# Attention: query and key weights laid out by dimension, bf16 parts copied to the stacks from SBUF to SBUF

## The chip, the cores and the metric

The kernel runs on one core of a Trainium2 chip. The metric is the time of one execution on the device, in microseconds (us), smaller is better. Before the change it is 1558.51 us, the median of three runs (1556.47 to 1564.34).

The core's engines run side by side and meet at semaphores: PE (TensorE: matrix products, written to the accumulator memory PSUM), DVE (VectorE), ACT (ScalarE), POOL (GpSimd) and SP, which computes nothing and issues DMAs. A DMA is carried out by up to 16 DMA engines, and adds to a semaphore when its data has landed.

## The reference

Eight blocks work on an activation of 8 batches x 256 tokens x 128 channels: a state space layer, a small mixture of experts, a long convolution, the same mixture again, then attention over tokens with rotary embedding (`at1` in the kernel), a transformer block with attention over the batch and a mixture of experts, attention over tokens with a mask (`at2`), and that transformer block again. The change touches `at1` and `at2` alone:

```
q, k, v = split(x @ w_qkv.T)                 # 16 heads of 8 channels
q, k = rope(q), rope(k)                      # at1; at2 has a bias on q and a mask instead
scores = einsum('bhqd,bhkd->bhqk', q, k) / sqrt(8)
attn   = softmax(scores)
out    = einsum('bhqk,bhkd->bhqd', attn, v) @ w_out.T + b_out
```

## The kernel before, in words

`attention` (line 1091) is written once and used for both layers. It goes over the 8 batches, and within a batch over 4 steps `j` of 4 heads each.

The scores need float32 accuracy, and the products run in bf16. So q and k of a batch are split into three bf16 parts each (`PARTS = 3`): POOL does that in `pool_parts` (L1451) into the tile `parts`, [128 channels, 3 parts, q or k, 256 tokens]. A score is then the sum over all nine pairs of a part of q and a part of k, and over the 8 channels of the head: 72 products. To get it from one matrix product, `q_stack` and `k_stack` hold 72 rows (partitions) x 16 heads x 256 tokens, with each part of q repeated against each part of k. Both stacks have two slots `r`, for the batch in work and the next.

The channel of a head must therefore come to lie along the partitions, and the heads along the free dimension, and in `parts` both lie along the partitions (channel = head x 8 + dimension). `sp_stacks` (L1467), run by SP, does that by a trip through DRAM: six DMAs of 64 KB write the parts to `scratch`, laid out by dimension (L1476); SP waits until all six have landed (semaphore `put`, L1477) and until PE has read the slot's old content (`st`, L1480); then three DMAs of 192 KB (one for each part of q, L1486) and one of 576 KB (k, L1487) read them back into the stacks, each part three times. Their source access patterns begin with a dimension of step 0 and count 3. They count up the semaphore `got`.

PE (`pe_step`, L1244) computes scores twice: with queries along the partitions for the maxima (`pe_sq`, L1179, in `at2` behind a product with the mask, L1174), and with keys along the partitions for the exponentials (`pe_st`, L1204); DVE takes the maxima (L1340), ACT the exponentials (L1417) and copies the maxima into the stack (L1401); `pe_pv` (L1216) multiplies by v. PE works a step ahead with `pe_sq`. So in the last step (j = 3) of a batch it needs the next batch's stacks, and waits there for `got` (L1252). In the same step it projects q and k of the batch after next (`pe_q`, `pe_k`, L1149); DVE takes them from PSUM (`dve_qk`, L1299), POOL splits them, SP moves them. A batch's stacks thus have from the end of one step j = 3 to the start of the next one to arrive.

The semaphore `put` guards `parts` as well: POOL (L1455) and, in `at2`, DVE (L1308) write a batch's parts only when the six DMAs of the batch before are done. Each engine runs its instructions in the order written; batches 1 to 6 are in a hardware loop (`Fori`) of two batches. SP writes out batches 0 and 1 and loops over the others.

At the start of a layer PE projects batch 0, then, when DVE has filled constant rows of `k_stack` (L1545) and taken q of batch 1, k of batch 1, and then waits for the stacks of batch 0 (L1514).

Of the kernel before, what the change touches and what calls it, by code (L numbers as in the profile page):

```python
# [37 lines left out]
HEADS, HD = 16, 8  # L38
# [1052 lines left out]
def attention(nc, m, name, dram, a, rope):  # L1091
# [9 lines left out]
    JS, GS = 4, HEADS // 4  # L1101
# [2 lines left out]
    STACK = PARTS * PARTS * HD  # L1104
    MAX_ROW = 96
    ROWS = MAX_ROW + PARTS * GS
    PUT, GOT = 16 * 2 * PARTS, 16 * (PARTS + 1)
    SCALE = float(HD) ** -0.5
    MASKED = not rope
    hidden = ~allowed_pairs()  # L1110
# [3 lines left out]
    with ExitStack() as own:  # L1114
        def sb(n, shape, dt=F32):
# [16 lines left out]
        rs = sb("rsum", [P, KT, GS])  # L1132
        on = sb("o", [P, 2, KT, DIM])
        ont = sb("o_t", [P, SEQ])
        k = sems(nc, own, "part sel zr vz bias xb qp kp vp qd kd p1 p2 pt put got v sq mx ms mtp mtc st ex pv oc to rs nm tu tc out xa",
                 f"{name}_")
        scratch = nc.dram_tensor(f"{name}_parts", (2, PARTS, HD, HEADS, SEQ), BF16, kind="Internal").ap()
        ps = m.ps
        SQ, ST, OB, MISC = (0, 1), (2, 4), 6, 7
        misc = ps[:, MISC, :]  # L1140
# [158 lines left out]
        def dve_qk(dve, b, n, read):  # L1299

            if not (isinstance(b, int) and b == 0):
                dve.wait_ge(k["pt"], b)
            if rope:
                nc.vector.tensor_tensor(t1[:, n, :], misc[:, 0:SEQ], a.cos[:], ALU.mult)
                nc.vector.tensor_tensor(t2[:, n, :], misc[:, SEQ:], a.sin[:], ALU.mult).then_inc(read, 1)
            else:
                if not (isinstance(b, int) and b == 0):
                    dve.wait_ge(k["put"], b * PUT)  # L1308
                for dst in (qk[:, n, :], parts[:, 0, n, :]):
                    if n == 0:  # L1310
# [155 lines left out]

        def sp_stacks(sp, b, r):  # L1467

            if isinstance(b, int) and b == 1:
                sp.wait_ge(k["got"], GOT)
            for c, ready in enumerate((k["p1"] if rope else k["kd"], k["p2"], k["pt"])):
                sp.wait_ge(ready, b + 1)
                for n in range(2):
                    sp.dma_start(scratch[n, c].rearrange("d h t -> h d t"), parts[:, c, n, :]).then_inc(k["put"], 16)  # L1476
            sp.wait_ge(k["put"], b * PUT + PUT)  # L1477
            if not (isinstance(b, int) and b <= 1):
                sp.wait_ge(k["put"], PUT)
                sp.wait_ge(k["st"], (b - 1) * JS * KT)  # L1480
            row = HEADS * SEQ
            k_part = bass.AP(scratch.tensor, scratch[1].offset, [[0, PARTS], [row, PARTS * HD], [1, row]])
            for c in range(PARTS):
                q_part = bass.AP(scratch.tensor, scratch[0, c].offset, [[0, PARTS], [row, HD], [1, row]])
                rows = slice(c * PARTS * HD, (c + 1) * PARTS * HD)
                sp.dma_start(q_stack[rows, r, :, :].rearrange("p h t -> p (h t)"), q_part).then_inc(k["got"], 16)  # L1486
            sp.dma_start(k_stack[0:STACK, r, :, :].rearrange("p h t -> p (h t)"), k_part).then_inc(k["got"], 16)  # L1487

        PAIRS = (BATCH - 2) // 2
        with nc.Block() as block:  # L1490
            @block.sync
            def _(sp):
                for stack in (q_stack, k_stack):
                    sp.dma_start(stack[STACK:MAX_ROW].bitcast(F32).rearrange("p r h t -> p (r h t)"),
                                 on_all_partitions(dram["zeros"], MAX_ROW - STACK)).then_inc(k["zr"], 16)
                sp_stacks(sp, 0, 0)
                sp_stacks(sp, 1, 1)
                with sp.Fori(0, PAIRS) as pair:
                    sp_stacks(sp, pair * 2 + 2, 0)
                    sp_stacks(sp, pair * 2 + 3, 1)  # L1500
# [779 lines left out]
def lay_out(inputs):  # L2280
# [6 lines left out]
    def rows(a):  # L2287
# [35 lines left out]
    inv = (np.float32(1) / np.power(np.float32(10000), half)).astype(np.float32)  # L2323
    angle = np.outer(inv, np.arange(SEQ, dtype=np.float32)).astype(np.float32)
    cos, sin = np.cos(angle), np.sin(angle)
    mask = np.where(allowed_pairs(), 0, NEG).astype(np.float32)
    same = np.arange(P) % PG
    d.update({
        "a1_wq1": wq[straight].T, "a1_wq2": wq[crossed].T, "a1_wk1": wk[straight].T, "a1_wk2": wk[crossed].T,
        "a1_wv": wv.T, "a1_wo": g["L1_attn_a_w_out"].T, "a1_bo": g["L1_attn_a_b_out"],  # L2330
        "a1_cos": np.tile(np.concatenate([cos, cos]), (HEADS, 1)),
        "a1_sin": np.tile(np.concatenate([-sin, sin]), (HEADS, 1)),
        "a2_wq": g["L1_attn_b_Wq"], "a2_wk": g["L1_attn_b_Wk"], "a2_wv": g["L1_attn_b_Wv"],
        "a2_wo": g["L1_attn_b_Wo"],
        "a2_bq": g["L1_attn_b_bq"].reshape(P, 1),
        "a2_bo": g["L1_attn_b_bo"],
        "a2_bv": g["L1_attn_b_bv"],
        "head_rows": (np.arange(P)[:, None] // MHD == np.arange(MH)[None, :]).astype(np.float32),
# [39 lines left out]
```

## Time and profile before

| | |
|---|---|
| median of three runs | 1558.51 us |
| the profiled execution | 1561.94 us |
| its span, first to last instruction | 1560.1 us |
| mean granted clock of TensorE | 0.807 |
| PE, DVE, ACT, POOL busy | 1027.6, 775.7, 650.0, 459.5 us |
| `at1`, from its first DMA to its last product | 465.5 to 757 us |
| `at2`, the same | 1027.6 to 1300 us |

The rows further down come from that one execution, and its times are microseconds from the start of the span. The difference of 1.8 us between the execution and its span lies outside the instructions. A granted clock of 1.00 is TensorE's upper level, 2.4 GHz, and 0.50 is 1.2 GHz; a stretch with a number between them had both.

### The profile page before, as it was taken

What the parts mean: (1) busy time and instruction counts of PE and PEld (TensorE: products, weight loads), DVE (VectorE), ACT (ScalarE), POOL (GpSimd) and SP (SyncE); (2) the same over time, 40 slices, a digit from 0 to 9 for tenths busy, and PEclk for the clock granted to TensorE, in tenths of its full rate; (3) what the DMA queues carried; (4) which work ended last, traced back from release to release, by engine and by line L of the source; (5) the groups of instructions that cost most, each with busy time, mean ns of one, the idle gap of its engine ahead of it and who ended that gap; (6) DMA issues with size and microseconds to landing.
All of it is one profiled execution on the core that took longest, in us unless ns stands there. A gap on an engine that the chain in (4) does not pass through costs nothing. (4 is left out here: it accounts for less than half of the span.)

```text
span 1560.1 us, 23518 instructions
## 1 busy us (share of the span) xinstructions
PE 1027.6 (66%) x7676; PEld 638.1 (41%) x7677; DVE 775.7 (50%) x1833; ACT 650.0 (42%) x1331; POOL 459.5 (29%) x439
## 2 busy tenths in 40 slices
PE   4799998775772865667676099028766775851990
PEld 2377676344451433343343055014434442430550
DVE  4778888124225654455365322555544553662224
ACT  4787783333330543345573022024443455730220
POOL 1078786222214111111123501540000101234015
PEclk9799999788785777777797599557888887965995
DMA  4412220800002111111200210111111110002001
GB/s 162 112 29 56 68 56 15 197 20 1 1 11 61 49 51 51 42 40 40 85 24 11 75 36 19 32 55 57 52 54 47 45 36 1 1 0 66 17 20 55
DMA packets 54770, 72.15 MB, mean 46 GB/s; under 512 B 4928, under 2 KB 45480, under 8 KB 51912
## 3 DMA queue, kind: packets, MB, share of 16 engines
q1 hardware_dynamic: 52648, 66.99, 14.5%
q0 software_dynamic: 2048, 4.20, 0.9%
q8 instruction: 44, 0.72, 0.2%
q14 instruction: 30, 0.25, 0.1%
HBM read 52.72 MB, written 14.22 MB: 43 GB/s over the span
## 5 line engine op out<-in xcount | busy, mean ns | idle before, releaser
L1340 DVE TENSOR_REDUCE at_max<-psum 128x2 f32<-128x512 f32 x256 | 164.7, 686 | 221.5 <-PE psum L1179 220.5
L1417 ACT ACTIVATE at_e<-psum 128x1024 f32<-128x1024 f32 x128 | 131.0, 1025 | 191.4 <-PE psum L1204 191.0
L466 POOL TENSOR_TENSOR h_state<-h_state,c_rows 128x1024 f32<-128x1024 f32 x64 | 150.4, 2372 | 83.6 <-DVE h_state L551 83.5
L551 DVE TENSOR_TENSOR_SCAN h_state<-decay,psum 128x1024 f32<-128x1024 f32 x64 | 142.8, 2273 | 31.1 <-PE psum L615 31.1
L1179 PE MATMUL psum<-at_k_stack,at_q_stack 72*128 72x256 bf16 x512 | 107.8, 322 | 60.9 <-DMA at_k_stack<-at_parts 58.4
L289 POOL TENSOR_TENSOR ln_rstd<-ln_var_eps,minus_half 128x4 f32<-128x4 f32 x52 | 53.3, 1026 | 306.5 <-DVE ln_var_eps L282 232.8
L615 PEld LDWEIGHTS psum<-b_diag,du_t 128*64 128x64 f32 x2048 | 114.6, 138 | 21.5 <-issue 18.3
L615 PE MATMUL psum<-b_diag,du_t 128*64 128x128 f32 x2048 | 118.7, 274 | 3.3 <-DVE h_state L551 3.1
L1401 ACT ACTIVATE at_q_stack<-psum 12x1024 bf16<-12x1024 bf16 x64 | 65.1, 1017 | 115.3 <-PE psum L1187 114.0
L356 PE MATMUL psum<-ident,x_norm 128*128 128x128 f32 x112 | 31.2, 434 | 106.4 <-ACT x_norm L311 106.4
L2009 ACT ACTIVATE ex_h<-psum 128x512 f32<-128x512 f32 x46 | 27.5, 597 | 170.8 <-PE psum L1954 170.8
L1216 PE MATMUL psum<-at_e,at_v 128*32 128x256 f32 x1024 | 85.4, 409 | 18.0 <-DVE at_o L1363 16.4
L1204 PE MATMUL psum<-at_q_stack,at_k_stack 108*128 108x256 bf16 x512 | 93.5, 314 | 1.9 <-ACT at_q_stack L1401 1.7
L311 ACT ACTIVATE x_norm<-x_res,ln_shift,ln_rstd 128x128 f32<-128x128 f32 x128 | 51.5, 481 | 101.2 <-POOL ln_shift L304 101.2
L747 ACT ACTIVATE b_diag<-ident,b_t 128x128 f32<-128x128 f32 x256 | 80.8, 387 | 21.1 <-PE psum L615 19.7
L1992 DVE COPY ex_x_tile_t<-psum 128x128 f32<-128x128 f32 x46 | 13.3, 292 | 151.5 <-PE psum L1945 151.5
L1179 PEld LDWEIGHTS psum<-at_k_stack,at_q_stack 72*128 72x128 bf16 x512 | 49.9, 113 | 94.0 <-issue 54.0
L1174 PE MATMUL psum<-a_mask_q,identb 128*128 128x112 bf16 (+1 forms) x128 | 37.2, 291 | 55.7 <-DMA at_k_stack<-at_parts 54.6
L1460 POOL TENSOR_TENSOR at_qk_parts<-at_qk,at_qk_parts 128x512 bf16<-128x512 f32 x16 | 18.8, 1176 | 184.2 <-DVE at_qk_parts L1313 183.5
L356 PEld LDWEIGHTS psum<-ident,x_norm 128*128 128x128 f32 x112 | 20.0, 217 | 116.4 <-ACT x_norm L311 116.4
L1204 PEld LDWEIGHTS psum<-at_q_stack,at_k_stack 108*128 108x128 bf16 x512 | 56.4, 113 | 21.6 <-issue 5.8
L629 PE MATMUL psum<-h_state,fold 128*64 128x512 f32 x256 | 61.6, 601 | 4.9 <-POOL h_state L466 4.4
(263 smaller groups left out, 2146.3 us busy)
## 6 DMA issues: line engine op xcount, KB each, us to landing
at_q_stack<-at_parts SPq DMA_DIRECT2D x48, 192.0 KB
at_k_stack<-at_parts SPq DMA_DIRECT2D x16, 576.0 KB
c_rows<-c_rows_scratch SPq DMA_DIRECT2D x32, 256.0 KB, 4.0
toeplitz<-kernel_scratch SPq DMA_DIRECT2D x8, 1024.0 KB, 10.8
at_parts<-at_qk_parts SPq DMA_DIRECT2D x96, 64.0 KB, 2.0
e_w<-in_m_w_dram SPq DMA_DIRECT2D x2, 2048.0 KB, 10.1
delta_twice<-delta SPq DMA_DIRECT2D x12, 256.0 KB, 4.8
sorted_out<-ex_o SPq DMA_DIRECT2D x46, 64.0 KB, 1.5
```

Source lines behind the costliest of these rows:

```text
L289: nc.gpsimd.tensor_tensor(m.rstd[:, tiles], m.ve[:, tiles], m.mhalf[:, tiles], ALU.pow).then_inc(power, 1)
L466: nc.gpsimd.tensor_tensor(hs[:, i % HSLOTS, :], hs[:, i % HSLOTS, :], ct[:, n % CSLOTS, :], ALU.mult).then_inc(s["ss_hc"], 1)
L551: nc.vector.tensor_tensor_scan(hs[:, i % HSLOTS, :], da[:, i % DSLOTS, :, :].rearrange("p b t -> p (b t)"), pair(2 * (i % 2)), 0.0, ALU.mu ...
L615: ins = nc.tensor.matmul(ps[j * HP:(j + 1) * HP, 2 * (i % 2) + t // GT, (t % GT) * P:(t % GT + 1) * P], dut[:, (n // NP) * HTILES + t, g * ...
L629: ins = nc.tensor.matmul(ps[r * HP:(r + 1) * HP, 4 + 2 * c + q, :], fold[:], hs[:, (2 * k + r) % HSLOTS, q * BANK:(q + 1) * BANK], start=( ...
L747: ins = nc.scalar.activation(diag[:, n % GSLOTS, j, t, :], m.ident[:], ACT.Copy, scale=bt[:, (n // NP) * HTILES + t, col:col + 1])
L1179: ins = nc.tensor.matmul(bank[:, c * SEQ:(c + 1) * SEQ], q_stack[0:STACK, r, h, qt * P:(qt + 1) * P], k_stack[0:STACK, r, h, :], start=(c ...
L1204: ins = nc.tensor.matmul(banks[:, g // 2, (g % 2) * SEQ:(g % 2 + 1) * SEQ], k_stack[:, r, h, i * P:(i + 1) * P], q_stack[:, r, h, :], star ...
L1216: ins = nc.tensor.matmul(o_psum[32 * g:32 * g + 32, :], v[:, r, i, 4 * j + g, :], e[:, j % 2, i, g, :], start=(i == 0), stop=(i == KT - 1) ...
L1340: nc.vector.tensor_reduce(mx[:, qt, 2 * pair:2 * pair + 2], ps[:, SQ[i % 2], :].rearrange("p (c t) -> p c t", c=2), AX.X, ALU.max).then_in ...
L1401: nc.scalar.activation(q_stack[MAX_ROW:ROWS, r, 4 * j:4 * j + GS, :], mtp.rearrange("p (a t) -> p a t", a=1).to_broadcast([PARTS * GS, GS, ...
L1417: nc.scalar.activation(e[:, j % 2, i, :, :].rearrange("p g t -> p (g t)"), ps[:, ST[i]:ST[i] + 2, :].rearrange("p a b -> p (a b)"), ACT.Ex ...
```

## The change

The columns of the q and k weights (and of the bias of q, and the rows of the rotary tables) are permuted on the host, so that channel = dimension x 16 + head in q and k: the 16 heads of one dimension lie on 16 neighbouring partitions of `parts`. `scratch` is gone, and so is `put`. For each part, `sp_stacks` copies the 128 partitions of q straight to 8 rows of `q_stack` (three rows apart, each 16 heads x 256 tokens), three times, and those of k in the same way to `k_stack`: 3 x 3 x 2 = 18 DMAs of 64 KB for a batch. The order of the 72 rows is another, the same for both stacks. The guard on `parts` is `got`, the guard on the slot's old content (`st`) stands ahead of the first DMA, and SP's loop over batches is written out.

```diff
-    PUT, GOT = 16 * 2 * PARTS, 16 * (PARTS + 1)
+    GOT = 16 * 2 * PARTS * PARTS
...
-                    dve.wait_ge(k["put"], b * PUT)
+                    dve.wait_ge(k["got"], b * GOT)
...
-                pool.wait_ge(k["put"], b * PUT)
+                pool.wait_ge(k["got"], b * GOT)
...
         def sp_stacks(sp, b, r):
-            if isinstance(b, int) and b == 1:
-                sp.wait_ge(k["got"], GOT)
+            if not (isinstance(b, int) and b <= 1):
+                sp.wait_ge(k["st"], (b - 1) * JS * KT)
+            rows = PARTS * HD
             for c, ready in enumerate((k["p1"] if rope else k["kd"], k["p2"], k["pt"])):
                 sp.wait_ge(ready, b + 1)
-                for n in range(2):
-                    sp.dma_start(scratch[n, c].rearrange("d h t -> h d t"), parts[:, c, n, :]).then_inc(k["put"], 16)
-            sp.wait_ge(k["put"], b * PUT + PUT)
-            if not (isinstance(b, int) and b <= 1):
-                sp.wait_ge(k["put"], PUT)
-                sp.wait_ge(k["st"], (b - 1) * JS * KT)
-            row = HEADS * SEQ
-            k_part = bass.AP(scratch.tensor, scratch[1].offset, [[0, PARTS], [row, PARTS * HD], [1, row]])
-            for c in range(PARTS):
-                q_part = bass.AP(scratch.tensor, scratch[0, c].offset, [[0, PARTS], [row, HD], [1, row]])
-                rows = slice(c * PARTS * HD, (c + 1) * PARTS * HD)
-                sp.dma_start(q_stack[rows, r, :, :].rearrange("p h t -> p (h t)"), q_part).then_inc(k["got"], 16)
-            sp.dma_start(k_stack[0:STACK, r, :, :].rearrange("p h t -> p (h t)"), k_part).then_inc(k["got"], 16)
+                for o in range(PARTS):
+                    sp.dma_start(q_stack[o * rows + c:(o + 1) * rows:PARTS, r, :, :], parts[:, c, 0, :])\
+                        .then_inc(k["got"], 16)
+                    sp.dma_start(k_stack[c * rows + o:(c + 1) * rows:PARTS, r, :, :], parts[:, c, 1, :])\
+                        .then_inc(k["got"], 16)
...
-                sp_stacks(sp, 0, 0)
-                sp_stacks(sp, 1, 1)
-                with sp.Fori(0, PAIRS) as pair:
-                    sp_stacks(sp, pair * 2 + 2, 0)
-                    sp_stacks(sp, pair * 2 + 3, 1)
+                for b in range(BATCH):
+                    sp_stacks(sp, b, b % 2)
...
+    by_dim = np.arange(DIM).reshape(HEADS, HD).T.reshape(-1)
...
-        "a1_wq1": wq[straight].T, "a1_wq2": wq[crossed].T, "a1_wk1": wk[straight].T, "a1_wk2": wk[crossed].T,
+        "a1_wq1": wq[straight][by_dim].T, "a1_wq2": wq[crossed][by_dim].T, "a1_wk1": wk[straight][by_dim].T,
+        "a1_wk2": wk[crossed][by_dim].T,
```

SP in `at1`, the DMAs of one batch in the loop, before (the shapes are those of the access patterns, outermost first; `p1`, `p2` and `pt` say that a part is ready; "..." stands for the second DMA of a part, the one for k):

```order
L1476 DMA at_parts<-at_qk_parts 16x8x256 [waits at1_p1]
...
L1476 DMA at_parts<-at_qk_parts 16x8x256 [waits at1_p2]
...
L1476 DMA at_parts<-at_qk_parts 16x8x256 [waits at1_pt]
...
L1480 ISA [waits at1_put]
L1486 DMA at_q_stack<-at_parts 24x1x4096 [waits at1_st]
L1486 DMA at_q_stack<-at_parts 24x1x4096 x2
L1487 DMA at_k_stack<-at_parts 72x1x4096
```

SP in `at1` of the changed kernel, from the constant rows to batch 2 ("..." stands for further pairs like the first two):

```order
L1484 DMA at_q_stack<-in_zeros_dram 24x4096
L1484 DMA at_k_stack<-in_zeros_dram 24x4096
L1474 DMA at_q_stack<-at_qk_parts 8x16x256 [waits at1_p1]
L1476 DMA at_k_stack<-at_qk_parts 8x16x256
...
L1474 DMA at_q_stack<-at_qk_parts 8x16x256 [waits at1_p2]
...
L1474 DMA at_q_stack<-at_qk_parts 8x16x256 [waits at1_pt]
...
L1474 DMA at_q_stack<-at_qk_parts 8x16x256 [waits at1_p1,at1_st]
```

Each of the three waits now stands ahead of six DMAs that write the stacks, three to each; the four DMAs that read DRAM and the wait between the two groups are gone, and the wait for `st` has moved from the seventh DMA to the first. On POOL, batch 1 of `at1`, before and then after:

```order
L1457 TENSOR_TENSOR at_qk_parts<-at_rot 128x512 [waits at1_put,at1_kd]
L1458 TENSOR_TENSOR at_qk<-at_rot 128x512
L1460 TENSOR_TENSOR at_qk_parts<-at_qk,at_qk_parts 128x512 [waits at1_p1]
L1461 TENSOR_TENSOR at_qk_rest<-at_qk,at_qk_parts 128x512
L1463 TENSOR_TENSOR at_qk_parts<-at_qk_rest,at_qk_parts 128x512 [waits at1_p2]
```

```order
L1456 TENSOR_TENSOR at_qk_parts<-at_rot 128x512 [waits at1_got,at1_kd]
L1457 TENSOR_TENSOR at_qk<-at_rot 128x512
L1459 TENSOR_TENSOR at_qk_parts<-at_qk,at_qk_parts 128x512 [waits at1_p1]
L1460 TENSOR_TENSOR at_qk_rest<-at_qk,at_qk_parts 128x512
L1462 TENSOR_TENSOR at_qk_parts<-at_qk_rest,at_qk_parts 128x512 [waits at1_p2]
```

The work is the same; the first instruction waits for the last stage of the transfer of the batch before, and no longer for its first. PE, ACT and DVE keep their instructions and their order, and DVE in `at2` has the same exchange of `put` for `got`.

## Rows read from the trace of the kernel before

**Rows 1.** Costliest groups: line, engine, tiles xcount | busy, mean ns | idle before, releaser.
```profile
L1179 PE MATMUL psum<-at_k_stack,at_q_stack 72*128 72x256 bf16 x512 | 107.8, 322 | 60.9 <-DMA at_k_stack<-at_parts 58.4
...
L1174 PE MATMUL psum<-a_mask_q,identb 128*128 128x112 bf16 (+1 forms) x128 | 37.2, 291 | 55.7 <-DMA at_k_stack<-at_parts 54.6
```

**Rows 2.** Timeline of SP: start, duration, line, operation [idle before, releaser].
```profile
475.63 5.84 SPq L1476 DMA_DIRECT2D at_parts<-at_qk_parts  x6
...
532.37 4.79 SPq L1476 DMA_DIRECT2D at_parts<-at_qk_parts  x6
...
1032.86 5.07 SPq L1476 DMA_DIRECT2D at_parts<-at_qk_parts  x6
...
1056.68 3.77 SPq L1476 DMA_DIRECT2D at_parts<-at_qk_parts  x6
...
1086.20 4.87 SPq L1476 DMA_DIRECT2D at_parts<-at_qk_parts  x6
...
1094.91 0.69 SPq L1487 DMA_DIRECT2D at_k_stack<-at_parts  x1
```

**Rows 3.** Timeline of PE in at1.
```profile
487.19 2.08 PE L1149 MATMUL psum<-at_xb,pack_late 128*128 128x256 f32 x4 [11.21 <-DVE at_rot L1305]
...
501.44 1.04 PE L1179 MATMUL psum<-at_k_stack,at_q_stack 72*128 72x256 bf16 x4 [12.18 <-DMA at_k_stack<-at_parts]
...
524.39 0.61 PE L1179 MATMUL psum<-at_k_stack,at_q_stack 72*128 72x256 bf16 x4 [1.07 <-DMA at_k_stack<-at_parts]
...
548.73 0.64 PE L1216 MATMUL psum<-at_e,at_v 128*32 128x256 f32 x8
557.99 1.03 PE L1179 MATMUL psum<-at_k_stack,at_q_stack 72*128 72x256 bf16 x4 [8.63 <-DMA at_k_stack<-at_parts]
...
727.48 1.03 PE L1179 MATMUL psum<-at_k_stack,at_q_stack 72*128 72x256 bf16 x4 [6.49 <-DMA at_k_stack<-at_parts]
```

**Rows 4.** Timeline of PE in at2.
```profile
1046.18 1.22 PE L1149 MATMUL psum<-at_xb,pack_late 128*128 128x256 f32 x2 [10.20 <-DVE at_qk_parts L1311]
1056.71 0.44 PE L1174 MATMUL psum<-a_mask_q,identb 128*128 128x312 bf16 x1 [9.31 <-DMA at_k_stack<-at_parts]
...
1080.30 0.31 PE L1174 MATMUL psum<-a_mask_q,identb 128*128 128x312 bf16 x1
...
1102.34 0.64 PE L1216 MATMUL psum<-at_e,at_v 128*32 128x256 f32 x8
1110.57 0.44 PE L1174 MATMUL psum<-a_mask_q,identb 128*128 128x312 bf16 x1 [7.58 <-DMA at_k_stack<-at_parts]
...
1268.42 0.44 PE L1174 MATMUL psum<-a_mask_q,identb 128*128 128x312 bf16 x1 [7.74 <-DMA at_k_stack<-at_parts]
```

**Rows 5.** Stretches: length, busy time (count) by engine, granted clock, DMA share, GB/s.
```profile
1086.00:1093.00 7.00, 6.31 (x63) 3.69 (x64) 4.21 (x12) 4.85 (x6) 3.77 (x4) 1.00 0.24 57
1096.00:1110.00 14.00, 6.35 (x68) 3.77 (x68) 4.38 (x14) 5.72 (x8) 0.00 (x0) 0.84 0.19 79
58.00:64.00 6.00, 2.51 (x10) 1.62 (x11) 5.81 (x5) 4.96 (x17) 0.00 (x0) 0.75 0.99 227
```

**Rows 6.** One line's DMAs: ns min/median/max to issue, first and last start; us to landing.
```profile
L1476 SPq DMA_DIRECT2D at_parts<-at_qk_parts x96: 517/594/614, 475.6 to 1248.2; - x96
...
DMA to landing us min/median/max: 2.0/2.0/3.1
```

**Rows 7.** The same of the SBUF to DRAM copies at L2034, 128x128 float32.
```profile
L2034 SPq DMA_DIRECT2D sorted_out<-ex_o x46: 332/332/363, 906.5 to 1521.3; - x46
```

**Rows 8.** Timeline of SP, eight SBUF to SBUF copies of 256 KB in the state space layer.
```profile
56.47 7.41 SPq L418 DMA_DIRECT2D delta_twice<-delta  x8
```

**Rows 9.** Timeline of DVE in at2.
```profile
1034.74 10.48 DVE L1545 COPY at_k_stack<-pick 12x1024 bf16<-12x1024 bf16 x8
```

**Rows 10.** Stretches within at2 and at1, columns as in rows 5.
```profile
1098.00:1100.00 2.00, 2.00 (x20) 1.59 (x19) 1.81 (x4) 1.69 (x3) 0.00 (x0) 1.00 0.17 74
1110.00:1112.00 2.00, 1.44 (x7) 1.04 (x8) 0.53 (x1) 0.00 (x0) 0.00 (x0) 0.50 0.00 0
...
538.00:540.00 2.00, 2.00 (x11) 1.68 (x10) 1.29 (x2) 0.57 (x2) 0.00 (x0) 0.50 0.08 20
```

More of the change, by code:

```diff
@@ L1134, in attention @@
         ont = sb("o_t", [P, SEQ])
-        k = sems(nc, own, "part sel zr vz bias xb qp kp vp qd kd p1 p2 pt put got v sq mx ms mtp mtc st ex pv oc to rs nm tu tc out xa",
+        k = sems(nc, own, "part sel zr vz bias xb qp kp vp qd kd p1 p2 pt got v sq mx ms mtp mtc st ex pv oc to rs nm tu tc out xa",
                  f"{name}_")
-        scratch = nc.dram_tensor(f"{name}_parts", (2, PARTS, HD, HEADS, SEQ), BF16, kind="Internal").ap()
         ps = m.ps
@@ L2328, in lay_out @@
     d.update({
-        "a1_wq1": wq[straight].T, "a1_wq2": wq[crossed].T, "a1_wk1": wk[straight].T, "a1_wk2": wk[crossed].T,
+        "a1_wq1": wq[straight][by_dim].T, "a1_wq2": wq[crossed][by_dim].T, "a1_wk1": wk[straight][by_dim].T,
+        "a1_wk2": wk[crossed][by_dim].T,
         "a1_wv": wv.T, "a1_wo": g["L1_attn_a_w_out"].T, "a1_bo": g["L1_attn_a_b_out"],
-        "a1_cos": np.tile(np.concatenate([cos, cos]), (HEADS, 1)),
-        "a1_sin": np.tile(np.concatenate([-sin, sin]), (HEADS, 1)),
-        "a2_wq": g["L1_attn_b_Wq"], "a2_wk": g["L1_attn_b_Wk"], "a2_wv": g["L1_attn_b_Wv"],
+        "a1_cos": np.repeat(np.concatenate([cos, cos]), HEADS, axis=0),
+        "a1_sin": np.repeat(np.concatenate([-sin, sin]), HEADS, axis=0),
+        "a2_wq": g["L1_attn_b_Wq"][:, by_dim], "a2_wk": g["L1_attn_b_Wk"][:, by_dim], "a2_wv": g["L1_attn_b_Wv"],
         "a2_wo": g["L1_attn_b_Wo"],
-        "a2_bq": g["L1_attn_b_bq"].reshape(P, 1),
+        "a2_bq": g["L1_attn_b_bq"][by_dim].reshape(P, 1),
         "a2_bo": g["L1_attn_b_bo"],
```

## The prediction

> **What bounds the kernel now.** I read the costliest groups first. Two lines there are the first score products of a step, in `at1` and in `at2`, and PE stands idle ahead of them for 58.4 and 54.6 us because a DMA into `k_stack` has not landed [rows 1]. So the two layers wait some 113 us for the stacks, and the question is where these waits lie and what they would give back. The timeline of PE answers that. In `at1` there is one at the start, 12.18 us, and from 557.99 to 727.48 one at the head of every batch, the first 8.63 and the last 6.49 us [rows 3]; in `at2` 9.31 us at the start, and from 1110.57 to 1268.42 one a batch, 7.58 to 7.74 us [rows 4]. During such a wait nothing else of the core works, and it has a second price: TensorE's granted clock is 1.00 just before it and 0.50 after it [rows 10], and four score products that take 0.61 us at the one level take 1.03 at the other [rows 3].
>
> Each layer also has one batch that did not wait, since batch 1 had been sent early. In `at1` its last step j = 3 begins at 524.39 (after 1.07 us) and PE is through with everything up to the next point of waiting at 548.73 + 0.64 = 549.37: 25.0 us [rows 3]. In `at2` it is 1080.30 to 1102.98: 22.7 us [rows 4]. These are samples of a batch whose stacks come in time, with the chains through DVE, ACT and POOL that set it. With the wait a batch takes (727.48 - 524.39) / 6 = 33.85 us in `at1` [rows 3] and (1268.42 - 1080.30) / 6 = 31.35 in `at2` [rows 4]. The differences, 8.9 and 8.7 us, are the wait and the slow products behind it.
>
> **The transfer before.** The timeline of SP gives it for `at2`: the first part is ready at 1086.20, the six writes are issued in 4.87 us, the last read is issued at 1094.91, and PE goes on at 1110.57 [rows 2, 4]. That is 24.4 us from the first part to the stacks. PE's need comes 1102.98 - 1086.20 = 16.8 us after the first part; in `at1` 549.37 - 532.37 = 17.0 [rows 2, 3]. These two are the deadlines that the new transfer has to meet. Most of the 24.4 is the read-back: from 1096 to 1110 the DMA engines are busy for a share of 0.19 at 79 GB/s [rows 5]. 0.19 of 16 is 3 engines, at 26 GB/s each, and 3 is the count with which those access patterns begin.
>
> **The transfer after.** It is bound by the larger of two things.
>
> Issue: each batch now has 18 DMAs of 64 KB on SP. The nearest row is the write of before, with the same bytes in the same 512-byte pieces and a three-dimensional pattern on one side: 0.594 us each [rows 6], and six in 3.77 us where SP waits for nothing, so 0.63 with the gaps [rows 2]. The parts come faster than that (the old six, held back by the second and the third part, take 4.87 us, and six of the new ones take 3.8 for the first part alone). The last one is issued 17 x 0.63 = 10.7 us after the first part is ready, and lands 2.0 us later [rows 6]: 12.7 us. Bounds: 17 x 0.33 + 2.0 = 7.6 by the copies at L2034 [rows 7]; 17 x 0.93 + 3.1 = 18.9 by the eight SBUF to SBUF copies that take 7.41 us to issue while the DMA engines are full [rows 8] and the slowest landing [rows 6].
>
> Bytes: 18 x 64 KB = 1.18 MB. A DMA engine moves 57 GB/s / (0.24 x 16) = 14.8 GB/s in 512-byte pieces to DRAM, and 227 / (0.99 x 16) = 14.3 from SBUF to SBUF in larger ones [rows 5]. If the new copies use as many engines as their patterns have outermost rows, as the reads of before do with 3, they use 8: 1.18 MB / (8 x 14.3) = 10.3 us, beside the issue and no longer than it; at 26 GB/s, 5.7 us.
>
> The Trainium skill, "DMA: Bandwidth & Descriptors", section "Why a DMA increments its semaphore by 16 and not by 1", states that a DMA uses the largest number of engines up to 16 that divides the outermost dimension of both its patterns. By that rule the count is 8, and the trace agrees for the old reads (0.19 of 16 is 3); no run here shows 8 yet.
>
> I take 12.7 us, by the row nearest in shape. That is 4 us inside both deadlines, so the waits from the second batch interval on go entirely.
>
> **The sum**, against the profiled execution of 1561.94 us.
> - `at1`, six intervals from 524.39 to 727.48: 203.1 - 6 x 25.0 = 53.2 us saved; and the 1.07 us ahead of them [rows 3].
> - `at2`, six intervals: 188.1 - 6 x 22.7 = 52.0 [rows 4].
> - Start of `at1`: first part at 475.63, stacks at 488.3; PE projects until 487.19 + 2.08 = 489.27 and no longer has to wait until 501.44 [rows 2, 3]. About 12.0, since DVE takes k of batch 1 ahead of its first maximum.
> - Start of `at2`: first part at 1032.86, stacks at 1045.6 [rows 2]. Here the guard shows: DVE is through with the constant rows at 1034.74 + 10.48 = 1045.22 [rows 9] and now waits for `got` to write q of batch 1, 0.35 us. Queued behind it are DVE's k and first maximum and PE's projection of k. PE ends that at 1046.18 + 0.35 + 1.22 = 1047.75 instead of being idle until 1056.71 [rows 4]: 8.9.
>
> Together 127 us: 1435 for the profiled execution, and 3.4 less for the median of the runs (1558.51 against 1561.94): **1431 us**.
>
> What I cost at nothing. The wait for `st`, now ahead of all 18: PE runs the score products that read the slot's old content in the same step ahead of its projection of k, and the first part comes after that projection; without this cover each us of it would shift the stacks by a us, of which 4 are free. The guard `got` on POOL and DVE from batch 2 on: PE waited for the same `got` before it projected the batch. On POOL, batch 1 of `at1`: k is taken at about 490, the stacks are there at 488.3; uncovered, it delays the second batch's parts, which are needed 20 us later. The written-out loop of SP: SP idles between batches. The permuted weights: same shapes. The next thing to be late is the chain inside a step, which the samples of 25.0 and 22.7 us contain.
>
> **Rivals.**
> 1. The stacks come a little late (issue or engines slower than the nearest row, 17 us < transfer < 24). At the upper bound of 18.9 the wait is 2 us a batch: 12 x 2.0 = 24, and the starts lose 5 and 6: 1466. At 21 us: 12 x 4.1 = 49, 16 for the starts, about 14 for the clock: 1510. For it: small pieces between SBUF and SBUF stand in no row, and the target rows are few. Against it: both sums end 4 us inside the deadline.
> 2. The waits go, but the clock does not gain, because other pauses keep TensorE slow: only the idle time comes back, 113 us: 1446. For it: even the batch without a wait in `at1` has a stretch at 0.50 [rows 10]. Against it: that stretch is already within its 25.0 us. The other way, if that stretch (some 6 us) went to the upper level, it would halve at best: 6 x 3 = 18 us less, 1413.
> 3. Slower: the copies run on as few engines as the old reads. 1.18 MB on 3 engines at 14.3 GB/s take 27.5 us, 29.5 with the landing: against 24.4 that is 5 us more wait in each of 12 intervals and 4 and 7 us at the starts: 1630. It decides from 24.4 us on, which is 1.18 MB in 22.4 us, 53 GB/s, or 6.6 GB/s for each of eight engines. Against it: less than half of every rate in rows 5.
> 4. Slower: each small DMA pays its 2.0 us by itself. 18 x 2.0 = 36 us, 11.6 more than before in 12 intervals and some 24 at the starts: 1721. Against it: six DMAs with that landing time are issued in 3.77 us and the reads follow within 2 us of the last [rows 2, 6], so landings overlap. The Trainium skill, same page, section "Rules for kernel authors", speaks against this change in that sense: it advises to join many small transfers into one and says that under 64 KB one mostly pays overhead. No row here shows 64 KB copies that don't overlap.
> 5. No change to be measured, as when another transfer of the same length took the place of the old one (24 us by chance).
>
> **Chances.** The forecast 0.66, rival 1 0.16, rival 2 0.11, rival 3 0.03, rival 4 0.02, rival 5 0.02. Range 1412 to 1466: from the clock staying up to the upper bound of the issue. A measurement here can tell about 0.5% from no change. Faster by more 0.93, within it 0.02, slower by more 0.05.
>
> **What would show it.** In the new profile no idle time of PE on the line of the first score products with a DMA as its releaser, but for a us at the starts; 18 DMAs a batch with 0.6 us each on SP; a DMA share near 0.5 while they run, against 0.19; batches 25 and 22.7 us apart. A share of 0.2 or DMAs that take over 0.9 us to issue would show rivals 3 or 1; batches without waits that are longer than the samples would show rival 2.

## The result, and the profile after

| | before | changed |
|---|---|---|
| median of four runs each, us | 1561.18 | 1435.27 (1432.9 to 1438.39) |
| profiled execution, us | 1561.94 | 1434.85 |
| span, us | 1560.1 | 1433.0 |
| mean granted clock of TensorE | 0.807 | 0.837 |

The ratio is 0.9197, with a 95% interval of 0.9164 to 0.923. The forecast was 1431, with a range of 1412 to 1466.

The costliest groups first, in the columns of [rows 1]. The same two groups of the changed kernel (their lines have moved up by one):

```profile
L1178 PE MATMUL psum<-at_k_stack,at_q_stack 72*128 72x256 bf16 x512 | 97.7, 298 | 2.5 <-DVE at_max L1339 2.3
...
L1173 PE MATMUL psum<-a_mask_q,identb 128*128 128x112 bf16 (+1 forms) x128 | 34.1, 266 | 1.4 <-DVE at_max L1339 0.2
```

Of 60.9 and 55.7 us of idle time, 2.5 and 1.4 are left, and what ends them is DVE and no DMA. The mean product has become shorter too, 322 to 298 and 291 to 266 ns, as the granted clock is higher: the products are the same.

The transfer. First SP in one steady batch of `at2` (start, duration), the first two and the last of 18, then all issues of one line (ns min/median/max, first and last start), then DVE at the start of `at2`, the only wait for the stacks of more than 1 us that is left:

```profile
1036.06 0.61 SPq L1474 DMA_DIRECT2D at_q_stack<-at_qk_parts  x1
1036.70 0.61 SPq L1476 DMA_DIRECT2D at_k_stack<-at_qk_parts  x1
...
1047.11 0.61 SPq L1476 DMA_DIRECT2D at_k_stack<-at_qk_parts  x1
```

```profile
L1474 SPq DMA_DIRECT2D at_q_stack<-at_qk_parts x144: 607/607/766, 475.4 to 1136.0; - x144
```

```profile
983.26 0.48 DVE L1310 TENSOR_SCALAR at_qk<-psum,pack_late 128x256 f32<-128x256 f32 x1 [1.44 <-DMA at_k_stack<-at_qk_parts]
```

One copy every 0.65 us, 17 of them in 11.05. The stages of that batch in the windows (length, busy time and count by engine, granted clock, DMA share, GB/s):

```profile
1040.00:1042.00 2.00, 1.73 (x23) 0.69 (x22) 0.82 (x6) 1.70 (x2) 0.00 (x0) 1.00 0.40 101
1042.00:1044.00 2.00, 2.00 (x21) 1.72 (x20) 1.69 (x5) 1.01 (x3) 0.00 (x0) 1.00 0.39 102
...
1048.00:1049.20 1.20, 1.20 (x14) 0.94 (x13) 1.01 (x3) 0.89 (x3) 0.00 (x0) 1.00 0.34 90
```

101 GB/s is 64 KB in 0.65 us, so the copies move as fast as SP issues them. They end near 1049.2, 13.1 us after the first part. At the start of `at2`, where the first part was ready at 969.46, DVE got the stacks at 983.26: 13.8 us. Before it was 24.4 in a steady batch and 1056.71 - 1032.86 = 23.9 at this start [rows 2, 4].

The batches, on PE's timeline, in answer to [rows 3, 4]: the first score products of the step j = 3 of batch 0 and of batch 6 in `at1`, then in `at2`:

```profile
514.91 0.61 PE L1178 MATMUL psum<-at_k_stack,at_q_stack 72*128 72x256 bf16 x4
...
665.96 0.61 PE L1178 MATMUL psum<-at_k_stack,at_q_stack 72*128 72x256 bf16 x4
...
1007.77 0.31 PE L1173 MATMUL psum<-a_mask_q,identb 128*128 128x312 bf16 x1
...
1142.25 0.31 PE L1173 MATMUL psum<-a_mask_q,identb 128*128 128x312 bf16 x1
```

None has idle time ahead of it. Six intervals are 151.05 us in `at1`, 25.2 each, and 134.48 in `at2`, 22.4 each.

One thing is worse than thought, the start of `at1`. PE, DVE and POOL there, in that order (the bracket behind a line of PE gives the idle time before it, and what ended it):

```profile
489.13 1.04 PE L1178 MATMUL psum<-at_k_stack,at_q_stack 72*128 72x256 bf16 x4
...
496.09 0.37 PE L1186 MATMUL psum<-identb,at_max_split 128*12 128x128 bf16 x2 [4.36 <-DVE at_max_split L1355]
```

```profile
492.49 1.11 DVE L1347 TENSOR_SCALAR at_max_split<-at_max 128x8 bf16<-128x8 f32 x1
493.63 1.07 DVE L1350 SCALAR_TENSOR_TENSOR at_max_rest<-at_max,at_max_split 128x8 f32<-128x8 f32 x1
494.74 0.17 DVE L1353 CAST at_max_split<-at_max_rest 128x8 bf16<-128x8 f32 x1
494.94 1.00 DVE L1355 TENSOR_TENSOR at_max_split<-at_max_rest,at_max_split 128x8 bf16<-128x8 f32 x1
```

```profile
492.42 1.15 POOL L1459 TENSOR_TENSOR at_qk_parts<-at_qk,at_qk_parts 128x512 bf16<-128x512 f32 x1
493.53 1.15 POOL L1460 TENSOR_TENSOR at_qk_rest<-at_qk,at_qk_parts 128x512 f32<-128x512 f32 x1
494.76 1.16 POOL L1462 TENSOR_TENSOR at_qk_parts<-at_qk_rest,at_qk_parts 128x512 bf16<-128x512 f32 x1
```

The first score product starts at 489.13, as forecast (489.27). But the four DVE instructions that split the maxima into bf16 parts, on tiles of 128 x 8, take 1.11, 1.07, 0.17 and 1.00 us, and PE's next product waits 4.36 us. The 0.17 is what each of them took before, when POOL was idle. Each long one ends where an instruction of POOL ends.

### The profile page after: what moved, and what is told of

Same layout as the page of the kernel before. It is cut to its first block and busy times, and to the rows that moved or that the text cites. A ratio compares the mean times of both kernels' runs of the same rounds, so it can differ in the third digit from the quotient of the medians.

```text
span 1433.0 us, 23592 instructions
## 1 busy us (share of the span) xinstructions
PE 1001.6 (70%) x7676; PEld 622.6 (43%) x7677; DVE 776.4 (54%) x1833; ACT 650.4 (45%) x1331; POOL 459.3 (32%) x439
## 5 line engine op out<-in xcount | busy, mean ns | idle before, releaser
L1339 DVE TENSOR_REDUCE at_max<-psum 128x2 f32<-128x512 f32 x256 | 163.8, 685 | 98.1 <-PE psum L1178 97.2
L615 PEld LDWEIGHTS psum<-b_diag,du_t 128*64 128x64 f32 x2048 | 114.6, 138 | 21.5 <-issue 18.3
L1178 PE MATMUL psum<-at_k_stack,at_q_stack 72*128 72x256 bf16 x512 | 97.7, 298 | 2.5 <-DVE at_max L1339 2.3
L747 ACT ACTIVATE b_diag<-ident,b_t 128x128 f32<-128x128 f32 x256 | 80.8, 387 | 21.1 <-PE psum L615 19.7
L1203 PE MATMUL psum<-at_q_stack,at_k_stack 108*128 108x256 bf16 x512 | 85.4, 293 | 2.1 <-ACT at_q_stack L1400 1.3
L736 ACT ACTIVATE decay<-delta_twice,pack_early 128x1020 f32<-128x1020 f32 x48 | 54.6, 1137 | 12.8 <-DVE h_state L551 12.7
L1178 PEld LDWEIGHTS psum<-at_k_stack,at_q_stack 72*128 72x128 bf16 x512 | 46.1, 105 | 32.3 <-issue 15.3
L1203 PEld LDWEIGHTS psum<-at_q_stack,at_k_stack 108*128 108x128 bf16 x512 | 51.9, 105 | 18.1 <-ACT at_q_stack L1400 3.0
## 6 DMA issues: line engine op xcount, KB each, us to landing
e_w<-in_m_w_dram SPq DMA_DIRECT2D x2, 2048.0 KB, 10.1
pack_late<-in_late_dram SPq DMA_DIRECT2D x1, 2807.0 KB, 11.7
```

The source lines that it names most:

```text
L615: ins = nc.tensor.matmul(ps[j * HP:(j + 1) * HP, 2 * (i % 2) + t // GT, (t % GT) * P:(t % GT + 1) * P], dut[:, (n // NP) * HTILES + t, g * ...
L736: nc.scalar.activation(da[:, i % DSLOTS, :, 1:], seqs(delta_twice(half, g))[:, :, 1:], ACT.Exp, scale=w.a_log[:, g, n % NP:n % NP + 1]).th ...
L747: ins = nc.scalar.activation(diag[:, n % GSLOTS, j, t, :], m.ident[:], ACT.Copy, scale=bt[:, (n // NP) * HTILES + t, col:col + 1])
L1178: ins = nc.tensor.matmul(bank[:, c * SEQ:(c + 1) * SEQ], q_stack[0:STACK, r, h, qt * P:(qt + 1) * P], k_stack[0:STACK, r, h, :], start=(c ...
L1203: ins = nc.tensor.matmul(banks[:, g // 2, (g % 2) * SEQ:(g % 2 + 1) * SEQ], k_stack[:, r, h, i * P:(i + 1) * P], q_stack[:, r, h, :], star ...
L1339: nc.vector.tensor_reduce(mx[:, qt, 2 * pair:2 * pair + 2], ps[:, SQ[i % 2], :].rearrange("p (c t) -> p c t", c=2), AX.X, ALU.max).then_in ...
```

## The experiments

All ratios are to runs of the kernel before on the same chip. Theory A in the first three sections: the stacks have a deadline some 17 us after the first part; a us ahead of it is worth nothing, a us behind it costs each of 12 intervals and both starts. Rival B: the transfer, or the trip through DRAM, is paid in full. Further on each run has its own A and B.

### A later transfer, still in time

The changed kernel with spare copies ahead of the 18 (later twelve of them); `got` counts them too:

```diff
+                for x in range(EXTRA if c == 0 else 0):
+                    sp.dma_start(spare[x * HD:(x + 1) * HD, :, :], parts[:, 0, x % 2, :]).then_inc(k["got"], 16)
```

> The changed kernel with four more copies of 64 KB a batch, to a tile that nobody reads, issued ahead of the 18; the stacks come 4 x 0.65 = 2.6 us later, 16.4 us after the first part in place of 13.8. Theory A (a deadline at 16.8 to 17.0 us; before it a us costs nothing): the steady batches keep their 25.0 and 22.4 us; only the two starts pay, 2.6 us each: 1435 + 5 = 1440 (1437 to 1447). Rival B (every us of transfer is paid in every batch, because something behind the stacks runs at their pace): 2.6 x 14 = 36 more: 1471.

Measured 1440.95 us, ratio 0.9235 (0.9215 to 0.9256). The one wait of PE for the stacks in `at1`, and SP's first spare copies ahead of it:

```profile
492.78 1.03 PE L1180 MATMUL psum<-at_k_stack,at_q_stack 72*128 72x256 bf16 x4 [2.67 <-DMA at_k_stack<-at_qk_parts]
```

```profile
476.47 2.75 SPq L1476 DMA_DIRECT2D at_spare<-at_qk_parts  x4
```

The transfer takes 492.78 - 476.47 = 16.3 us. Only the two starts pay: PE these 2.67 us, and in `at2` DVE waits 4.45 us in place of 1.44. Behind the starts PE has a single wait for the stacks, of 0.2 us. Theory A holds, rival B's 1471 is far off: the slack inside the deadline is real, and this run uses up nearly all of it.

### A transfer behind the deadline

> As the kernel with four spare copies, with twelve: the stacks come 7.8 us later, 21.6 us after the first part, 4.7 us behind the deadline. Theory A: a wait of 4.7 us on a DMA ahead of the first score products in 12 intervals, 57 us, 16 for the two starts, 1508; and with the clock falling behind each wait, as in the kernel before, about 1 us more a batch, 1520 (1500 to 1530). Without the clock's part 1508. Rival B (every us paid): 7.8 x 14 = 109 more, 1544 or above. Rival C (there are some us of slack that the samples did not show, as the need moves with the batch): below 1490.

Measured 1571.33 us, ratio 1.0089 (1.0071 to 1.0106): level with the kernel before within 1%, and 51 us above theory A's 1520. In `at2`, windows of one batch, then SP and PE in another:

```profile
1096.00:1098.00 2.00, 1.73 (x23) 0.58 (x21) 0.94 (x7) 1.57 (x2) 0.09 (x1) 1.00 0.65 59
1098.00:1100.00 2.00, 2.00 (x21) 1.73 (x20) 1.64 (x4) 1.01 (x3) 0.00 (x0) 1.00 0.65 68
...
1110.00:1112.00 2.00, 0.00 (x0) 0.00 (x0) 0.00 (x0) 0.00 (x0) 0.00 (x0) 0.67 0.62 130
```

```profile
1155.30 7.79 SPq L1476 DMA_DIRECT2D at_spare<-at_qk_parts  x12
```

```profile
1179.65 0.44 PE L1175 MATMUL psum<-a_mask_q,identb 128*128 128x312 bf16 x1 [7.60 <-DMA at_k_stack<-at_qk_parts]
```

The transfer takes 1179.65 - 1155.30 = 24.35 us and not 21.6, as long as that of before (24.4), and the time is again that of the kernel before within 1%. So my size for thirty copies was wrong: the spare ones, which alone had been issued in the first two windows, run at 59 to 68 GB/s. The last window, near the batch's end, shows 130. The spare ones go to eight neighbouring partitions, those into the stacks to eight that lie three apart. That was the next test:

```diff
-                    sp.dma_start(spare[x * HD:(x + 1) * HD, :, :], parts[:, 0, x % 2, :]).then_inc(k["got"], 16)
+                    sp.dma_start(spare[x // 3 * 24 + x % 3:x // 3 * 24 + 24:3, :, :], parts[:, 0, x % 2, :]).then_inc(k["got"], 16)
```

> The kernel with twelve spare copies again, where each spare copy goes to 8 partitions that lie three apart, as those into the stacks do, and no longer to 8 neighbouring ones. With neighbouring ones the transfer took 22 to 24.4 us and not 21.6: the windows at its head show 57 to 78 GB/s at an engine share of 0.65, where the changed kernel has 100 GB/s at 0.40. Theory A (copies to neighbouring partitions are slower by themselves; a us behind the deadline of 16.8 costs a us in each interval): the spare copies run at the pace of their issue, 100 GB/s at 0.4, the stacks come 21.6 us after the first part, 4.8 behind the deadline; 12 x 4.8 = 58, the starts 2 x 8 = 16, the clock 14: 1523 (1508 to 1535), 48 less than with neighbouring partitions. Rival B (copies that read the same part again and again are slow, or thirty copies overfill the queues): the time stays within 10 us of 1571.

Measured 1526.89 us, ratio 0.9804 (0.9772 to 0.9836), as theory A had it, 44 us below the same bytes on neighbouring partitions. SP, PE, and a window of spare copies:

```profile
1066.95 7.76 SPq L1476 DMA_DIRECT2D at_spare<-at_qk_parts  x12
```

```profile
1088.71 0.44 PE L1175 MATMUL psum<-a_mask_q,identb 128*128 128x312 bf16 x1 [5.02 <-DMA at_k_stack<-at_qk_parts]
```

```profile
1042.00:1044.00 2.00, 1.84 (x10) 1.15 (x11) 0.65 (x2) 1.02 (x1) 0.00 (x0) 0.50 0.39 101
```

21.76 us from the first issue to PE, a wait of 5.02, and 101 GB/s at a share of 0.39. The deadline thus holds on both sides, and the destination's partitions set the pace of a copy. The Trainium skill, "SBUF — State Buffer", section "Door 1: The DMA port swizzle", states that four neighbouring partitions share one port to the DMA engines, at some 27 GB/s. By that page eight neighbours reach two ports, which gives an estimate of 54 GB/s, and eight rows three apart reach six. The trace agrees in direction, and roughly in size: 59 to 68 GB/s. That the ports are the reason no run here shows by itself.

### Which half of the change did it

The kernel before, with the read-back alone written otherwise, without the dimension of step 0 and count 3. First twelve reads, each into neighbouring rows:

```diff
-            k_part = bass.AP(scratch.tensor, scratch[1].offset, [[0, PARTS], [row, PARTS * HD], [1, row]])
+            k_part = bass.AP(scratch.tensor, scratch[1].offset, [[row, PARTS * HD], [1, row]])
...
-                q_part = bass.AP(scratch.tensor, scratch[0, c].offset, [[0, PARTS], [row, HD], [1, row]])
+                q_part = bass.AP(scratch.tensor, scratch[0, c].offset, [[row, HD], [1, row]])
+                for o in range(PARTS):
+                    rows = slice((c * PARTS + o) * HD, (c * PARTS + o + 1) * HD)
...
```

> The kernel before, with its trip through DRAM. Only the read-back is written otherwise: without the repeating dimension of step 0 and count 3, as nine copies of 8 rows of q_stack and three of 24 rows of k_stack. Theory A (what the change bought is the read-back's time: three engines before, eight after; any transfer that ends inside 16.8 us buys the same): the first part to the last write takes 6.4 us with its landing, twelve reads of 0.6 us follow and land 2.0 us later, 15.6 us in all. The waits on the first score products go in all steady batches, batches lie 25 and 22.5 us apart, the time is 1437 us (1425 to 1455, as the starts of the layers get back a little less). Rival B (the trip through DRAM itself, its wait between writes and reads and its doubled bytes, is what cost): the idle time ahead of the first score products stays above 4 us a batch and the time above 1500.

Measured 1510.12 us, ratio 0.9702 (0.968 to 0.9723): between the two. SP's first write, first read and last read of a batch, PE, and a window of another batch:

```profile
1052.42 4.87 SPq L1476 DMA_DIRECT2D at_parts<-at_qk_parts  x6
1058.87 0.96 SPq L1487 DMA_DIRECT2D at_q_stack<-at_parts  x3
...
1062.68 0.32 SPq L1489 DMA_DIRECT2D at_k_stack<-at_parts  x1
```

```profile
1073.67 0.44 PE L1174 MATMUL psum<-a_mask_q,identb 128*128 128x312 bf16 x1 [4.46 <-DMA at_k_stack<-at_parts]
```

```profile
1091.50:1094.00 2.50, 2.50 (x31) 1.62 (x27) 1.29 (x2) 1.98 (x4) 0.00 (x0) 1.00 0.74 98
```

The transfer is 21.25 us here (19.7 to 21.5 in other batches behind the starts). More engines work (a share of 0.74 against 0.19 [rows 5]), and the rate goes from 79 to 98 GB/s in this window, to 119 at most in others. I had counted the issues (which take 0.3 us each here) and not the bytes. Since these reads too go to neighbouring rows, I ran them into rows three apart, 18 of them, as the changed kernel writes:

```diff
+                for o in range(PARTS):
+                    q_rows = q_stack[o * rows + c:(o + 1) * rows:PARTS, r, :, :]
+                    k_rows = k_stack[c * rows + o:(c + 1) * rows:PARTS, r, :, :]
+                    sp.dma_start(q_rows.rearrange("p h t -> p (h t)"), q_part).then_inc(k["got"], 16)
+                    sp.dma_start(k_rows.rearrange("p h t -> p (h t)"), k_part).then_inc(k["got"], 16)
```

> The kernel before, with its trip through DRAM and its order of channels. The read-back alone is written as the changed kernel writes its copies: 18 reads of 64 KB, each into 8 rows of a stack that lie three apart. The earlier kernel with twelve reads, nine of them into 8 neighbouring rows, moved 94 to 119 GB/s and had its stacks 20.1 to 21.3 us after the first part, 6.4 us of it before the first read. Theory A (neighbouring destination rows held that one back, as the spare copies showed: 57 to 78 GB/s against 100 and over three apart): the 18 issues take some 6 us, the reads run at 125 to 135 GB/s, about 9 us, and the stacks are there 16 to 18 us after the first part, up to 1.2 us behind the deadline of 16.8: 1440 to 1470. The trip alone would then cost 6.4 us of transfer a batch, of which the slack covers three. Rival B (reads from DRAM in 8 KB rows go at about 100 GB/s whatever the rows): 20 us and over, 1495 to 1515 as before it. The changed kernel at 1435 against this one is then the price of the trip.

Measured 1502.83 us, ratio 0.9649 (0.963 to 0.9667), so the forecast of theory A failed. SP and PE:

```profile
1049.16 4.87 SPq L1476 DMA_DIRECT2D at_parts<-at_qk_parts  x6
1055.60 0.66 SPq L1489 DMA_DIRECT2D at_q_stack<-at_parts  x1
...
1066.67 0.60 SPq L1490 DMA_DIRECT2D at_k_stack<-at_parts  x1
```

```profile
1069.61 0.44 PE L1174 MATMUL psum<-a_mask_q,identb 128*128 128x312 bf16 x1 [3.65 <-DMA at_k_stack<-at_parts]
```

The time fits rival B. Its reason was not put to the test: a read into rows three apart takes 0.60 us to issue, one into neighbouring rows 0.30, so 18 take 11.7 us, and at 64 KB in 0.65 us no rate above 101 GB/s could show. This makes it a close comparison with the changed kernel, though. From the first read on this kernel does what the changed one does, with the same 0.65 us from copy to copy, and is 20.45 us from part to stacks (1049.16 to 1069.61). The 6.44 us ahead of the first read are the trip, and cost 1502.83 - 1435.27 = 68 us, nearly all of it for the part behind the deadline; the form of the read-back was the other 57 of the 124 to its own runs of before (1559.39). The new form of the read-back alone misses the deadline. Taking away the trip alone would miss it too, at 24.4 - 6.4 = 18 us by this sum; that was not tried.

### What sets the pace of the copies

```diff
-                    sp.dma_start(q_stack[o * rows + c:(o + 1) * rows:PARTS, r, :, :], parts[:, c, 0, :])\
+                    sp.dma_start(q_stack[o * rows + c:(o + 1) * rows:PARTS, r, :, 0:P], parts[:, c, 0, 0:P])\
```

and the same for k; two DMAs fill both stacks with zeros at a layer's start, and SP waits for them.

> The changed kernel, whose 18 copies a batch move only the first 128 of the 256 tokens; the other half of the stacks is filled with zeros once at a layer's start, so the kernel leaves half of the scores out (the products run as before). Same 18 issues, half the bytes. Theory A (the transfer runs at the pace at which SP issues: 18 x 0.65 us, and 64 KB in 0.65 us is the 100 GB/s that the changed kernel shows): the first to the last issue stays 11.0 us, the DMA rate falls to 50 GB/s and the share of the engines from 0.40 to about 0.2; the stacks are there 13 us after the first part and the time stays at 1435 (1430 to 1440). Rival B (the bytes set the pace, SP is held back by full queues): issues come closer than 0.6 us, the rate stays near 100 GB/s, the transfer takes 7 to 8 us and DVE's wait of 1.44 us at the start of at2 goes.

One run, 1450.34 us, 15 above the changed kernel. The zeros account for it: 1.5 MB each for two stacks at a layer's start, a wait of 5.30 us on PE in `at1` and a projection of k that comes 10.1 us later in `at2` (idle 21.74 ahead of it, 11.61 in the changed kernel). I had not priced them. What the run was for it shows in the steady batches, which begin at 1051.24, 1073.79 and 1096.13. All issues of one line (ns min/median/max), and a window:

```profile
L1474 SPq DMA_DIRECT2D at_q_stack<-at_qk_parts x144: 593/607/796, 480.8 to 1151.3; - x144
...
1057.00:1059.00 2.00, 2.00 (x20) 1.71 (x19) 1.56 (x4) 1.01 (x3) 0.00 (x0) 1.00 0.24 50
```

Half the bytes, the same 0.65 us from issue to issue, half the rate, batches 22.4 us apart as before. SP's issue sets the pace, not the bytes. What makes an issue 0.61 us long is not shown; the number of pieces was the same in both kernels.

### DVE held by POOL

```diff
+            CH = 4
+            W = SEQ // CH
+            cut = [slice(x * W, (x + 1) * W) for x in range(CH)]
...
-            nc.gpsimd.tensor_tensor(parts[:, 1, :, :], qk[:], parts[:, 0, :, :], ALU.subtract)
+            for x in cut:
+                nc.gpsimd.tensor_tensor(parts[:, 1, :, x], qk[:, :, x], parts[:, 0, :, x], ALU.subtract)
```

and so for the other four.

> The changed kernel with each of POOL's five instructions that write a batch's parts cut in four along the tokens (64 of q and 64 of k each); same elements, same order of the parts. What it is to tell: at the start of at1, and once in every batch there, DVE's small operations that split the maxima take about 1 us in place of 0.17, and PE waits 1.8 us for them, while an instruction of POOL of 1.1 to 1.2 us runs. Theory A (a small DVE operation between SBUF tiles is held until POOL's running instruction ends): with instructions a quarter as long the three splits lose 0.3 us each at most, the wait on the split shrinks from 1.8 to below 0.6 us a batch in at1, and the start of at1 gains 2.5 us: 1435 - 8 x 1.2 - 2.5, and up to 1.3 us a batch where the clock no longer falls: 1415 to 1425. Rival B (DVE gets its turn only at the end of POOL's whole queue, or POOL's fixed cost makes fifteen more instructions longer by over 4 us a batch, so that the splits wait as long or the parts come late): 1435 or more.

Measured 1421.94 us, ratio 0.9127 (0.9106 to 0.9148). The split at the start of `at1`, one of POOL's cut instructions beside it, and PE there and in a batch of `at2`:

```profile
495.10 0.17 DVE L1347 TENSOR_SCALAR at_max_split<-at_max 128x8 bf16<-128x8 f32 x1
495.31 0.37 DVE L1350 SCALAR_TENSOR_TENSOR at_max_rest<-at_max,at_max_split 128x8 f32<-128x8 f32 x1
495.71 0.35 DVE L1353 CAST at_max_split<-at_max_rest 128x8 bf16<-128x8 f32 x1
496.10 0.34 DVE L1355 TENSOR_TENSOR at_max_split<-at_max_rest,at_max_split 128x8 bf16<-128x8 f32 x1
```

```profile
495.23 1.58 POOL L1466 TENSOR_TENSOR at_qk_parts<-at_qk,at_qk_parts 128x128 bf16<-128x128 f32 x4
```

```profile
491.74 1.03 PE L1178 MATMUL psum<-at_k_stack,at_q_stack 72*128 72x256 bf16 x4 [5.93 <-DMA at_k_stack<-at_qk_parts]
...
1006.93 0.28 PE L1186 MATMUL psum<-identb,at_max_split 128*12 128x128 bf16 x2 [0.49 <-DVE at_max_split L1355]
```

With instructions of 0.39 us on POOL, DVE's take 0.34 to 0.37 in place of 1.0. Theory A holds: each is held until the instruction that runs on POOL ends. The Trainium skill agrees, "SBUF — State Buffer", section "Who interferes with whom": VectorE and GpSimd share a pair of ports, and whoever has it keeps it for the whole instruction. DVE's reductions from PSUM (L1339) run beside POOL as well and are not held: four take 2.68 us at this start in both traces. The cut has two costs: batch 0's parts come later (the wait of 5.93), and in `at2` POOL's longer run now reaches into a split. So I cut only where it pays, the last three instructions, in `at1`, from batch 1 on:

```diff
+            CH = 4 if rope and not (isinstance(b, int) and b == 0) else 1
```

> The changed kernel with POOL's last three instructions on a batch's parts cut in four along the tokens, only in at1 and only from batch 1 on (the first two, batch 0 and at2 as in the changed kernel). From the kernel with all of them cut: there DVE's split operations took 0.34 to 0.39 us beside POOL, in place of 1.0, and batches of at1 came 22.6 to 23.8 us apart in place of 25.0; but the stacks of batch 0 of at1 came 2.6 us late, those of a later batch just in time, and in at2 a wait of 0.5 us a batch on the split was new. Theory A (each of these is by itself): at1's batches stay at 22.6 to 23.8, its start has no wait on a DMA and gains 2 to 3 us, at2 keeps the 22.4 of the changed kernel: 1422 - 2.6 - 7 x 0.5 = 1416 (1411 to 1421). Rival B (the gain in at1 came from cutting the first two as well, since DVE's rotation or maxima run beside them): batches of at1 back at 24 to 25, 1425 or more.

Measured 1416.49 us, ratio 0.9096 (0.9073 to 0.9118), the fastest of all. PE's projections of q at the end of batch 0, of batch 1 and of batch 4 in `at1`; then PE's pause for the split in one batch and the clock behind it (windows), in the changed kernel and in this one:

```profile
512.46 1.13 PE L1148 MATMUL psum<-at_xb,pack_late 128*128 128x256 f32 x4 [0.21 <-ACT at_q_stack L1400]
...
535.17 1.13 PE L1148 MATMUL psum<-at_xb,pack_late 128*128 128x256 f32 x4
...
602.72 1.12 PE L1148 MATMUL psum<-at_xb,pack_late 128*128 128x256 f32 x4
```

```profile
526.95 0.28 PE L1186 MATMUL psum<-identb,at_max_split 128*12 128x128 bf16 x2 [1.78 <-DVE at_max_split L1355]
...
528.00:530.00 2.00, 1.89 (x11) 1.42 (x9) 1.29 (x2) 1.05 (x3) 0.00 (x0) 0.62 0.40 100
530.00:532.00 2.00, 2.00 (x12) 1.52 (x10) 1.23 (x3) 1.02 (x1) 0.00 (x0) 0.53 0.39 98
```

```profile
522.95 0.28 PE L1186 MATMUL psum<-identb,at_max_split 128*12 128x128 bf16 x2 [0.67 <-DVE at_max_split L1355]
...
524.00:526.00 2.00, 1.89 (x17) 1.56 (x16) 1.55 (x3) 1.53 (x4) 1.25 (x4) 1.00 0.40 100
526.00:528.00 2.00, 0.79 (x10) 0.43 (x11) 1.86 (x8) 1.56 (x2) 0.00 (x0) 1.00 0.39 101
```

Batches of 90.26 / 4 = 22.6 us in place of 25. PE's pause for the split was 1.8 us in the changed kernel, and the granted clock fell to 0.62 and 0.53 behind it; with 0.67 us it stays at 1.00.

## Why the prediction came out

**The bound and the deadlines.** Right. The waits for the stacks were the bound, and with five transfers, 16.3, 20.45, 21.25, 21.76 and 24.35 us in the batches shown, the time is 1441, 1503, 1510, 1527 and 1571: hardly anything is lost on the near side of the deadline (5.7 us against the changed kernel), and 16 to 18 us for each us beyond it, in 12 intervals and two starts. The deadline itself can be read in each late run, as the moment at which PE runs dry: in the four batches of `at2` shown, that is 16.74 to 16.80 us after the first part (1088.71 - 5.02 - 1066.95, and so on), as forecast.

**The transfer.** Forecast 12.7 us, measured 13.1 to 13.8: 0.65 us from copy to copy in place of 0.63, by the nearest row as chosen. That the issue and not the bytes sets it is shown by the run with half the bytes. The share was forecast near 0.5 and is 0.40, 6.4 engines of 15.8 GB/s each, where 14.3 was taken. The count of eight engines behind that forecast is not borne out: with twelve spare copies, which have the same shape, the share is 0.65, 10.4 of 16. So the rule, as the prediction applied it, does not give the count for these copies; the forecast of the time did not hang on it, since the issue was the longer of the two.

**What was costed at nothing.** It cost nothing but at the start of `at2`, where DVE's wait for `got` was 1.44 us and not 0.35. In the changed kernel's trace SP's wait ahead of a batch always ends with the part, never with `st`, and no wait of POOL in the two layers ends with a DMA.

**The intervals.** `at1`: 203.1 - 151.05 = 52.0 us saved, forecast 53.2. `at2`: 188.1 - 134.48 = 53.6, forecast 52.0. The batches that did not wait were fair samples. But I took the 25.0 us of `at1` for the chain of a batch, and the last experiment shows that 2.4 of them were the split held by POOL and the low clock behind it. The kernel before has the same wait, 1.77 us at 536.35, ahead of the low clock in [rows 10].

**The starts.** `at2`: from the first part to the step j = 3 of batch 0, 1080.30 - 1032.86 = 47.44 before [rows 2, 4] and 1007.77 - 969.46 = 38.31 after: 9.1 saved, forecast 8.9. `at1`: 524.39 - 475.63 = 48.76 [rows 2, 3] against 514.91 - 475.4 = 39.5: 9.2 saved, forecast 13.1. This is the term that was mis-sized, by 3.9 us. The score products start when I said. But coming 12 us sooner, their maxima are split while POOL works on the parts of batch 1, and before they were split after it. I priced POOL's wait and not what POOL would run beside. With POOL's instructions cut, the same stretch goes from 489.13 to 515.36 (26.2 us, changed kernel) to 489.58 to 512.46 (22.9): 3.3 of the missing 3.9.

**The sum.** 52.0 + 53.6 + 9.1 + 9.2 = 124, and the profiled execution gained 127.1, as forecast: 1434.85 against 1435. The rest lies behind the sixth interval, where the last batch runs at a higher clock (29.61 to 28.16 us in `at1`, 31.81 to 29.15 in `at2`). So 4 us too much at one start were made up by 4 that I had not counted: that the sum came out to a us is luck. The 4 us between the medians, 1431 and 1435.27, come mostly from the 3.4 that I took off because the profiled execution of before lay above its median; that of the changed kernel does not.

**The rivals.** A late transfer (1) was within reach: it begins some 3 us later. Rival 2 is out, the clock gained (0.807 to 0.837). Rivals 3 and 4 are out by the transfer's 13 us: 18 small copies overlap, and one that lands 2 us after its issue costs 0.65. Rival 5, no change, is out by 126 us. The other way of rival 2, down to 1413, is in substance the last experiment: the clock is held up there once the split no longer waits.

## What to carry to other kernels

For a transfer behind a pipeline, work out the deadline first, from a batch in the same trace that did not wait: then ask only which forms meet it. Here the form of the read-back alone did not meet it, and 2.5 us more on the near side cost 5.7 us in all. And when a wait goes, look at what the freed engine now runs beside: here a tiny VectorE operation between SBUF tiles, 0.17 us by itself, took 1.0 to 1.1 us, up to the end of the GpSimd instruction that was running.

## What was not expected of the hardware

- Copies of 64 KB from SBUF to SBUF ran at 59 to 68 GB/s into eight neighbouring partitions, at an engine share of 0.65, and at 101 GB/s and 0.39, the pace of their issue, into eight that lie three apart; 44 us of the kernel's time hang on that.
- SP took 0.60 us to issue a read of 8 rows of 8 KB from DRAM into partitions three apart, and 0.30 into neighbouring ones. Copies from SBUF take 0.61 into either. Why is open.
- Cutting three GpSimd instructions of 1.15 us into twelve of 0.39 made them longer (1.57 us for four) and the kernel 16 us faster by the ratios (0.9197 to 0.9096), 19 by the medians.
